# Values of five context chunks projected ahead of the second cross attention, and kept in HBM

### Which function is being tuned?

```python
def _L1_xattn_ref(x, cond, q_w, q_b, kv_w, kv_b, proj_w, proj_b):
    q = (x @ q_w + q_b).reshape(B, N, H, hd).transpose(0, 2, 1, 3)
    kv = (cond @ kv_w + kv_b).reshape(B, condN, 2, H, hd)
    k = kv[:, :, 0].transpose(0, 2, 1, 3)
    v = kv[:, :, 1].transpose(0, 2, 1, 3)
    attn = jnp.einsum('bhnd,bhmd->bhnm', q * scale, k)
    attn = jax.nn.softmax(attn, axis=-1)
    out = jnp.einsum('bhnm,bhmd->bhnd', attn, v)
    out = out.transpose(0, 2, 1, 3).reshape(B, N, C)
    return out @ proj_w + proj_b
...
x = x + _L0_xattn_ref(_layernorm(x, axis=-1), ctx_768, ...)
x = x + _L0_attn_ref(...)      # state space model
x = x + _L0_ffn_ref(...)       # attention, then 8 dense experts
x = x + _L1_xattn_ref(_layernorm(x, axis=-1), ctx_768, ...)
x = x + _L1_attn_ref(...)      # linear attention, convolution, MLP
x = x + _L1_ffn_ref(...)       # sets of 16 rows
```

### Which lines change?

The values of chunks 3 to 7 of attention L1 are projected in the state space stage: TensorE makes each in two steps (`hoisted`), ScalarE copies them to SBUF, and a DMA stores them in a tensor in HBM, `scratch_v`. In the loop of L1 their `v` steps are gone and one DMA per chunk loads them. Of 44 warming matmuls of TensorE in the state space stage, 30 give way. The context chunks are loaded ahead of the weights; the weights of the first three experts, which were loaded at the start of that stage, are loaded in and after it. Behind attention L1, the loads of the last stages wait for the last `pv` step and not for the residual; ten multiplications of VectorE (`cw`) are ahead of the wait for the projections, and a clearing of `wide` is on GpSimd. Many semaphores are shared by both attentions, with offsets; this part of the diff is left out.

```diff
+HOISTED = tuple(range(3, 8))
+PAIRS_HOISTED = 2 * len(HOISTED)
...
-            made = (w in values and 0 < c < NCH - 2) or (w in keys and c + 3 < NCH)
+            loaded = c + 2 in hoisted
+            made = (w in values and 0 < c < NCH - 2 and not loaded) or (w in keys and c + 3 < NCH)
             plan += some(1, limit) + score(c * UNITS + 2 * w + 2) + (sums[1:] if single else [])
             plan += some(1, limit) + score(c * UNITS + 2 * w + 3)
             plan += some(n - 2 - made, limit)
-            if c and w in values and c + 2 < NCH:
+            if loaded and w < 3:
+                plan.append((("k2", c + 2, 0), ("k1", c + 2, 1), ("k2", c + 2, 1))[w])
+            elif c and w in values and c + 2 < NCH:
                 plan += [("k2", c + 2, 0), ("k1", c + 2, 1)] if w == 0 else [("k2", c + 2, 1)]
             if w == 5 and c + 3 < NCH:
                 plan.append(("k1", c + 3, 0))
-            if w in values and 0 < c < NCH - 2:
+            if w in values and 0 < c < NCH - 2 and not loaded:
                 plan += [("v", c + 2, k) for k in values[w]]
             if w in keys and c + 3 < NCH:
                 plan += [("k", c + 3, k) for k in keys[w]]
...
+        scratch_v = nc.dram_tensor("scratch_v", [len(HOISTED), P, TPC * H * VD], F32).ap()
...
-        m_hc = af(EARLY * 4096, 2 * NS * TOK).rearrange("p (b k) -> p b k", b=2)
+        m_hc = af(3 * 4096, 2 * NS * TOK).rearrange("p (b k) -> p b k", b=2)
+        h_ctx = af(4096, 2 * 2 * CK).rearrange("p (b c k) -> p b c k", b=2, c=2)
+        h_v = af(4096 + 4 * CK, 2 * TPC * H * VD).rearrange("p (b n) -> p b n", b=2)
+        h_vt = h_v.rearrange("p b (t h d) -> p b t h d", t=TPC, h=H)
+        H_BANKS = ((6, 7), (5, 0))
...
-                            sp.wait_ge(sem(f"{lay}_v_full"), 4 * (c + 1))
+                            if c not in LOADED[lay]:
+                                sp.wait_ge(*of(lay, "v_full", 4 * (made(lay, c) + 1)))
                             load_ctx(lay, c % 2, (c + 2) * CK)
-                sp.wait_ge(sem(f"{lay}_v_full"), 4 * NCH)
+                    if c in LOADED[lay]:
+                        sp.wait_ge(sem(f"{lay}_pv_done"), (c - VBUFS + 1) * UNITS + 2)
+                        load(vv[:, c % VBUFS].rearrange("p t h d -> p (t h d)"), scratch_v[LOADED[lay].index(c)],
+                             f"{lay}_loaded{c % VBUFS}")
+                sp.wait_ge(*of(lay, "v_full", 4 * made(lay, NCH)))
                 later_weights()
...
+            def hoisted_ctx(j):
+
+                if j >= 2:
+                    sp.wait_ge(sem("h_full"), 2 * (j - 1))
+                at = HOISTED[j] * CK
+                load(h_ctx[:, j % 2, 0], a["ctxT"][0:P, at:at + CK], f"h_ctx_in{j % 2}")
+                for part in range(2):
+                    load(h_ctx[part * TAIL:(part + 1) * TAIL, j % 2, 1], a["ctxT"][P:CC, at:at + CK], f"h_ctx_in{j % 2}")
+
+            def store_values(j):
+
+                sp.wait_ge(sem("h_ones"), 1)
+                sp.wait_ge(sem("h_out"), 2 * j + 2)
+                sp.dma_start(scratch_v[j], h_v[:, j % 2]).then_inc(sem(f"h_stored{j % 2}"), 16)
+
+            def expert(e):
                 load(ew[e]["W1"], chunked(a["ffn_W1"][e]), f"expert_in{e}")
                 load(ew[e]["W2"], chunked(a["ffn_W2"][e]), f"expert_in{e}")
-            query_and_key_weights("L1")
+
             tail_weights("L1")
             value_weights("L1")
+            hoisted_ctx(0)
+            hoisted_ctx(1)
+            query_and_key_weights("L1")
             load(wx[:, 1], chunked(a["L1_wo"]), "L1_wo_in")
+            hoisted_ctx(2)
+            store_values(0)
             sp.wait_ge(*done_of("bcT_ready"))
             sp.dma_start(scratch_bc, m_["bcT"][RANK:RANK + 2 * NS]).then_inc(sem("bc_out"), 16)
             sp.wait_ge(sem("bc_out"), 16)
             load(m_["bc"], scratch_bc.rearrange("n t -> (n t)").partition_broadcast(P), "bc_in")
+            for j in range(1, len(HOISTED)):
+                if j + 2 < len(HOISTED):
+                    hoisted_ctx(j + 2)
+                store_values(j)
+                if j == 2:
+                    expert(0)
+            for j in range(2):
+                sp.wait_ge(sem(f"h_stored{j}"), 16 * len(HOISTED[j::2]))
+            for e in range(1, EARLY):
+                expert(e)
             sp.wait_ge(*done_of("mamba_done"))
             for e in range(EARLY, NE):
-                load(ew[e]["W1"], chunked(a["ffn_W1"][e]), f"expert_in{e}")
-                load(ew[e]["W2"], chunked(a["ffn_W2"][e]), f"expert_in{e}")
+                expert(e)
...
             attention_loads("L1", weights1)
-            sp.wait_ge(*done_of("L1_attended"))
+            sp.wait_ge(sem("L1_pv_done"), NCH * UNITS + 2)
             load(rows1, a["rows1"].partition_broadcast(P), "rows1_in")
             load(mlp_w2, chunked(a["w1_W2"]), "W2_in")
             load(f1, a["f1"].rearrange("(k p) n -> p k n", p=P), "f1_in")
...
             attention("L0")
+            pool.wait_ge(*done_of("L0_attended"))
+            nc.gpsimd.memset(h_vt[:, :, :, :, HD:HD + 1], 1.0).then_inc(sem("h_ones"), 1)
             pool.wait_ge(*done_of("ffn_done"))
             attention("L1")
+            pool.wait_ge(*done_of("Gy_full"))
+            nc.gpsimd.memset(wide, 0.0).then_inc(sem("wide_clear"), 1)
...
                     if kind == "pv":
                         t, hf = n // 2, n % 2
                         if n == 0:
-                            pe.wait_ge(sem(f"{lay}_v_out"), 4 * (c + 1))
+                            if c in LOADED[lay]:
+                                at = [n for n in LOADED[lay] if n % VBUFS == c % VBUFS].index(c)
+                                pe.wait_ge(sem(f"{lay}_loaded{c % VBUFS}"), 16 * (at + 1))
+                            else:
+                                pe.wait_ge(sem(f"{lay}_v_out"), 4 * (made(lay, c) + 1))
                             pe.wait_ge(sem(f"{lay}_ot_out"), c + 1)
...
+
+            def hoisted(i):
+
+                j, half = i // 2, i % 2
+                if i == 0:
+                    pe.wait_ge(sem("L1_wkv_in"), 16 * KC)
+                    pe.wait_ge(sem("L1_wv_in"), 16)
+                if half == 0:
+                    pe.wait_ge(sem(f"h_ctx_in{j % 2}"), 16 * PROJECTION_LOADS * (j // 2 + 1))
+                if i >= 2:
+                    pe.wait_ge(sem("h_out"), i - 1)
+                tiles = [t for t in range(4 * half, 4 * half + 4) if t < TPC]
+                for t in tiles:
+                    mm(pb[H_BANKS[i % 2][t // 2 % 2]][:, (t % 2) * D:(t % 2 + 1) * D], h_ctx[:, j % 2, 0, t * P:(t + 1) * P],
+                       wkv[:, 0, 1], start=(t % 2 == 0), stop=False, skip_group_check=True)
+                for t in sorted(tiles, key=lambda t: (t % 2, t)):
+                    rows_of = TAILS[t // 2 % 2]
+                    last = mm(pb[H_BANKS[i % 2][t // 2 % 2]][:, (t % 2) * D:(t % 2 + 1) * D],
+                              h_ctx[rows_of, j % 2, 1, t * P:(t + 1) * P], wkv[rows_of, 1, 1], start=False,
+                              skip_group_check=True)
+                last.then_inc(sem("h_full"), 1)
...
                             "in_proj_full" if n in (NB - 1, 2 * NB - 1) else None)
-                keep_clock(30, 6)
+                hoisted(0)
+                pe.wait_ge(*done_of("conv_ready"))
+                hoisted(1)
+                hoisted(2)
                 pe.wait_ge(*done_of("xi_ready"))
...
                 for b in range(NB):
+                    for i in (range(3, 11), (11, 12), (13, 14), (15,))[b]:
+                        if i < PAIRS_HOISTED:
+                            hoisted(i)
                     if b == NB - 1:
-                        keep_clock(14, 6)
+                        pe.wait_ge(sem("h_out"), min(PAIRS_HOISTED, 14))
+                        if PAIRS_HOISTED < 16:
+                            keep_clock(14, 6)
                     pe.wait_ge(sem("weighted"), b + 1)
                     for n in range(NS):
                         if (b, n) == (NB - 1, NS // 2):
@@ -792,6 +894,7 @@
...
+                pe.wait_ge(sem("h_out"), PAIRS_HOISTED)
                 keep_clock(3, 6)
                 pe.wait_ge(*done_of("y_ready"))
...
                 copy_T(xT, 6, f"{lay}_aT_full", f"{lay}_aT_ready")
+            def hoisted(i):
+                j, half = i // 2, i % 2
+                if half == 0 and j >= 2:
+                    act.wait_ge(sem(f"h_stored{j % 2}"), 16 * (j // 2))
+                act.wait_ge(sem("h_full"), i + 1)
+                for n, bank in enumerate(H_BANKS[i % 2]):
+                    at = 4 * half + 2 * n
+                    tiles = min(2, TPC - at)
+                    ins = nc.scalar.copy(h_vt[:, j % 2, at:at + tiles, :, 0:HD],
+                                         pb[bank][:, 0:tiles * D].rearrange("p (t h d) -> p t h d", t=tiles, h=H))
+                ins.then_inc(sem("h_out"), 1)
+
...
```

(57 more changed lines are left out.)

59 lines of the change are left out of this document (27 added, 32 removed).

### Where does the old version spend its time?

One profiled execution on the slowest core, in us unless ns is written; L12 is line 12 of the kernel. 1 busy time (PEld: TensorE's weight loads), 2 busy tenths in 40 slices (PEclk: granted clock), 3 DMA queues, 4 the chain that ended last, 5 costly groups with the idle time before them and its releaser, 6 DMA issues.

```text
span 1199.2 us, 30458 instructions
## 1 busy us (share of the span) xinstructions
PE 1105.2 (92%) x12991; PEld 734.1 (61%) x12991; DVE 719.8 (60%) x1357; ACT 714.8 (60%) x1387; POOL 209.0 (17%) x126
## 2 busy tenths in 40 slices
PE   7999999999999999617799999999999999999777
PEld 4456666666666666517697456666666666666565
DVE  3776666666666673588323686666666566664343
ACT  4477666677776668352212477667676676767331
POOL 1332122222221110000001331222212212210000
PEclk9999999999999999857999999999999999999899
DMA  9764444434434360530832954444344344350550
GB/s 206 166 147 115 111 124 125 117 97 105 124 105 106 86 198 3 198 120 1 313 100 49 214 127 122 124 124 103 103 114 118 101 109 125 91 157 3 197 181 5
DMA packets 82905, 144.93 MB, mean 121 GB/s; under 512 B 10056, under 2 KB 72400, under 8 KB 82256
## 3 DMA queue, kind: packets, MB, share of 16 engines
q1 hardware_dynamic: 81488, 142.06, 43.2%
q0 software_dynamic: 384, 0.79, 0.5%
q10 hardware_dynamic: 896, 0.12, 0.1%
HBM read 64.64 MB, written 0.15 MB: 54 GB/s over the span
## 4 chain that ended last, share of the span: by engine, by line
PE 66%; DVE 18%; ACT 8%; issue 3%; DMA 3%; SPq 1%; DVEq 0%; ACTq 0%
PE ring L587 35%; PE st L587 17%; PE ot L587 13%; DVE mpart L1325 8%; ACT work L1061 5%; DVE work L1349 1%; DVE work L1345 1%; DMA qst<-rowb 1%; DVE arena L1464 1%; ACT work L1067 1%; DMA arena<-arena 1%; SPq L407 1%; DMA arena<-rows 1%; DMA warena<-ctxT 0%; ACT arena L1096 0%
## 5 line engine op out<-in xcount | busy, mean ns | idle before, releaser
L1325 DVE TENSOR_REDUCE mpart<-ring 128x1 f32<-128x448 f32 x896 | 529.4, 620 | 292.6 <-PE ring L587 288.2
L1061 ACT ACTIVATE work<-st 128x512 f32<-128x512 f32 x784 | 407.3, 601 | 133.7 <-PE st L587 133.0
L587 PE MATMUL ring<-arena,qst 96*128 96x448 bf16 x896 | 284.6, 357 | 5.6 <-DVE mpart L1325 4.2
L587 PE MATMUL st<-qst,arena 97*128 97x128 bf16 x3136 | 240.4, 219 | 3.9 <-DMA qst<-rowb 3.9
L587 PEld LDWEIGHTS st<-qst,arena 97*128 97x128 bf16 x3136 | 205.9, 98 | 45.3 <-ACT work L1061 6.3
L587 PE MATMUL ot<-work,arena 128*17 128x128 f32 x6272 | 228.1, 275 | 3.6 <-issue 0.8
L587 PEld LDWEIGHTS ot<-work,arena 128*17 128x17 f32 x6272 | 144.9, 97 | 67.1 <-issue 30.4
L541 POOL TENSOR_TENSOR arena<-arena 128x896 f32<-128x896 f32 x52 | 98.2, 1888 | 348.7 <-ACT arena L1033 346.8
L587 PEld LDWEIGHTS ring<-arena,qst 96*128 96x128 bf16 x896 | 79.9, 97 | 114.2 <-issue 77.0
L548 POOL TENSOR_TENSOR arena<-arena 128x896 bf16<-128x896 f32 x52 | 98.3, 1890 | 275.8 <-ACT arena L1037 275.4
L587 PE MATMUL ring<-wkv,warena 128*128 128x256 f32 (+1 forms) x616 | 124.9, 400 | 3.0
(11 more groups left out here) (285 smaller groups left out, 776.5 us busy)
## 6 DMA issues: line engine op xcount, KB each, us to landing
arena<-arena SPq DMA_DIRECT2D x336, 224.0 KB, 3.5
arena<-ffn_W SPq DMA_DIRECT2D x16, 1024.0 KB, 13.1
warena<-ctxT SPq DMA_DIRECT2D x60, 224.0 KB, 4.8
warena<-ctxT SPq DMA_DIRECT2D x26, 448.0 KB, 4.4
arena<-f SPq DMA_DIRECT2D x2, 4096.0 KB, 25.0
arena<-scratch_bc SPq DMA_DIRECT2D x1, 2048.0 KB, 7.0
arena<-rows SPq DMA_DIRECT2D x1, 1792.0 KB, 6.9
wkv<-L_wkv SPq DMA_DIRECT2D x8, 128.0 KB, 6.1
```

The costliest lines, as they stand in the source:

```text
L587: return nc.tensor.matmul(o, l, r, start=start, stop=stop, **kw)
L1061: nc.scalar.activation(pbuf[:, n % 2, half * 512:(half + 1) * 512], st[:, 2 * (n % 2) + half], ACT.Exp).then_inc(*signal(f"{lay}_exp_done"))
L1325: V.reduce_max(mpart[:, 2 * h + hf:2 * h + hf + 1], ring[:, BANKS[step][0], 0:HALF], AX_X).then_inc(*signal(f"{lay}_b_max"))
```

### What were the times without the change?

| | before |
|---|---|
| time, median of 3 (lowest to highest) | 1204.85 us (1203.16 to 1205.57) |
| the profiled execution: its time, its span | 1200.95 us, 1199.2 us |
| busy: TensorE, VectorE, ScalarE, GpSimd | 92%, 60%, 60%, 17% |
| granted TensorE clock, mean | 0.972 |
| chain that ended last | TensorE 66%, VectorE 18%, ScalarE 8%, issue 3%, DMA 3% |
| HBM read, written | 64.64 MB, 0.15 MB |

### Faster or slower?

New time over old: 0.9748, so faster.

The changed kernel takes 1172.34 us (median of 4 runs, 1169.46 to 1178.83) against 1204.01 us before (median of 4). The ratio is 0.9748, with a 95% interval of 0.9722 to 0.9774: 31.7 us less. The forecast was 1182 us, 1174 to 1190 us.

The account below looks back on a forecast made before the run. TensorE was taken to set the pace in the second attention's loop, VectorE to limit the state space stage. 21.5 - 1.5 + 2.8 = 22.8 us less gives 1182 us, 1174 to 1190 us in 8 cases of 10.

Parts of the forecast that it names:

- the loop term: Second attention's loop: value projections leave TensorE, 4.7 us a chunk, 23.5 us for five chunks, 21.5 us counted as gained.
- A second discount: Second attention's loop: with TensorE less dominant, some waits for maxima and exponentials show, so 21.5 us counted, not 23.5.
- the additions fit in the gaps: State space stage, VectorE the limit: up to 28 us of TensorE and about 9 us of ScalarE fit in gaps.
- The hold-up: State space stage: a projection ahead of a step on the chain may delay it, 1.5 us lost.
- The loads cost nothing: Second attention's loop: five loads of about 1 MB, DMA queues at 0.43, have most of an iteration to land.
- The rival: Loads delay the maxima's row 4 us in five iterations, state space hold-up is 10 us: 1210 us; slower given 0.04.
- The last stages: After the second attention: earlier load of bias rows, 1.5 us, and multiplications off the chain, 1.3 us; 2.8 us gained.
- The early load of the rows: Last stages: the bias rows' load, a 6.92 us wait, starts some 8 us earlier; 1.5 us gained.
- The ten multiplications: Last stages: 2.11 us of multiplications leave the chain, in part for a wait on TensorE; 1.3 us gained.

### Why was the prediction wrong in size?

The direction and the main mechanism held; the time, 1172.34 us, came out below the range of 1174 to 1190 us. The forecast was 22.8 us less, measured are 31.7.

**Main cause of the outcome.** Projecting the values of a chunk took 5.4 us of TensorE in a loop where TensorE is idle 0.24 us a chunk; five such projections went to a stage that waits for VectorE. Five steps of the loop (a step is the time of one chunk) fell from 163.79 to 136.77 us, 27.02 us, and TensorE's busy time in them fell by the same 27.02 us. That is 27 of the 31.5 us between the two profiled executions.

**The step that failed: the size of the loop term.** The prediction counted 21.5 us for it, and it was 27.02. It read 5.7 us a chunk from the groups of value matmuls, and took 4.7 because groups overlap in the pipeline. The size of that cut was a guess. The groups of a step add up to 5.8 us over five whole steps (17.8 and 11.3 us), and the step lost 5.41: the overlap is 0.4 us and not 1. This makes 3.5 us of the miss. The timeline had the number in it, nearly: 3.00 and 2.55 us from the start of each of the two blocks to the start of the matmul behind it.

**A second discount that the kernel did not pay.** The prediction took off 2 more us, as waits for maxima and exponentials would show once TensorE has less to do. Such waits exist: with the values taken out and the old order of the other steps kept, the step was 28.89 us and not 27.35, TensorE idled 1.20 us a step, and the kernel took 1179.88 us. With the value matmuls cut down but their place in the shared banks kept, the step was 30.22 us, of which 1.5 are the small matmuls left and 1.66 idle. The change avoids them, as it also moves the casts of the keys and the maxima; its step has no more idle time than before, 0.24 us. The prediction does not mention that part of the diff; it is worth 1.54 us a step, 7.7 us in all.

The loop term is 5.5 of the 8.7 us by which the forecast of 22.8 us and the 31.5 us between the profiled executions differ. Of the rest, 1.3 us are the state space stage, 1.2 the last stages, and 0.7 lie where the forecast had nothing.

**The state space stage took nearly all of the work in its gaps: right, with a cost that varies.** The prediction said that VectorE is the limit there and the additions fit in the gaps, save that a projection ahead of a step on the chain may hold it up, 1.5 us. TensorE's busy time in the stage rose from 44.20 to 63.87 us, ScalarE's from 27.64 to 36.62, and the stage from 80.93 to 81.13 us. The hold-up did occur: VectorE waited 0.9 us longer for a product that stands behind the first projection, and got 0.7 us back at the end of the stage. In the kernel with the old order of the attention's steps, whose code in this stage is the same, the hold-up was 3.2 us, with a granted clock of 0.71 from 500 to 505 us in place of 1.00, and the stage took 84.16 us. So the 0.2 us of the profiled execution are in part luck.

**The loads cost nothing: right.** The share of the DMA queues in the five steps rose from 0.46 to 0.61, and TensorE's idle time stayed 1.21 us. The rival, 4 us a step for the row of maxima, did not show.

**The last stages: 2.8 us forecast, 3.97 found, and the nearness is luck.** The early load of the rows was put at 1.5 us and gave 0.97. The ten multiplications were put at 1.3 us and gave 2.0 (3.77 to 1.75 us between the operations around them). The moved clearing, which the sum had left out, gave 0.6. Against these 3.6 us, the convolution and the MLP took 1.9 us more in each of the four kernels with these edits, with the granted clock at 0.84 in the MLP and not 1.00. The other 2.3 us came from the stretch between the biases and the masking of the product of keys and values, 16.76 us at a granted clock of 1.00 against 19.07 at 0.82; a kernel without these edits had 16.77 there as well. With these edits alone the kernel took 1199.5 us against 1201.41. The prediction had no term for the clock.

**Left open.** 1.1 us of the difference between the profiled executions lies ahead of the first change of work, in the first 491 us. The same instructions took 490.2 to 494.4 us there in the eight profiled executions, so it is not taken as an effect. What sets the granted clock lower in the MLP in every kernel with the last stages' edits was not tested.

### What carries over to other kernels?

When an engine is busy for all but 1% of a loop and a block of its work leaves, take the block's price from the timeline, as the distance from its start to the start of the next instruction; the sum of its groups is only a little above that (5.8 against 5.4 us here), so no round discount is due. Ask also how the steps that stay will meet: the same removal gave 3.87 or 5.41 us a step, and the difference of 1.54 us is what one VectorE operation took longer where GpSimd's subtraction ran beside it. Work moved to a stage that is bound by another engine can be nearly free even when it is large: 19.7 us of TensorE and 9.0 of ScalarE cost 0.2 us in one execution and 3.2 us in another, where the granted clock fell while a moved block stood ahead of a product that the stage waits for. Split the gain of a short stage into its parts before it is put down to the edits: 3.97 us less in the last stages were 3.6 us saved, 1.9 lost and 2.3 of a faster clock.

### What did the runs show of the hardware?

An operation of GpSimd held up one of VectorE. The scaling of the accumulator (two operands in SBUF) takes 0.68 us alone. It took 2.22 us where GpSimd's subtraction, 1.89 us, had started 0.23 us ahead of it, and ended 0.56 us after that one's end (759.18 + 1.89 = 761.07; 759.41 + 2.22 = 761.63). With the value matmuls and their copies both cut, the scaling started 0.27 us ahead of GpSimd's end, took 0.82 us, and again ended 0.55 us after that end. The maxima, which read PSUM, kept their 0.62 us beside GpSimd's operations, and so did a sum with one operand in SBUF and one in PSUM, 0.69 us in each of the five steps of the changed kernel, where GpSimd's subtraction started 0.25 us into it. The Trainium skill, "SBUF — State Buffer", section "Who interferes with whom", says that a VectorE instruction with two SBUF inputs contends with a GpSimd instruction that reads SBUF, and that the ports they share are an exclusive lock, where the order of issue decides who is blocked. The traces agree, by the 0.55 us that remained after GpSimd's end in both kernels. No run moved GpSimd's subtraction alone.

The granted clock drops at places that differ between executions of nearly the same kernel. The experts' stage took 75.0 us at a granted clock of 1.00 in the kernels before and after and in three others, and 79.1 us at 0.94 in three of the kernels that change nothing in it. The window of the kernel before:

```profile
573.00:648.00 75.00, 68.73 (x456) 61.85 (x456) 19.19 (x65) 14.96 (x48) 0.06 (x1) 1.00 0.49 165
```

and of the one with the last stages' edits alone:

```profile
573.00:652.00 79.00, 72.87 (x456) 64.81 (x455) 19.12 (x65) 14.96 (x48) 0.07 (x1) 0.94 0.47 157
```

In the second, a part of the stretch ran at the lower of the two levels, 1.2 and not 2.4 GHz, and the stage took 4 us more. In the MLP of the last stages the slower stretch went with an edit: 10.53 us at 0.84 in four kernels, 8.90 us at 1.00 in the four others. The length of one of the five loop steps, in contrast, repeated to 0.02 us within each kernel (32.76, 30.22, 29.96, 28.89 or 27.35 us), all at a granted clock of 1.00, so it tells edits apart that the medians of whole runs, with 4 to 11 us between lowest and highest, do not.
